# Gated experts: expert numbers in a PSUM bank, tiny scalar operations as tensor ones, gate masks and sums spread over the chunk in two halves

**Profile.** The page is one execution under the profiler, slowest core; times in us unless marked ns, Lnnn a source line. Parts: engine busy times, 40 slices in busy tenths (PEclk is TensorE's granted clock), DMA queues, the critical chain, the costliest instruction groups (busy, mean ns, idle before and its releaser), DMA issues. The chain is left out here.

```text
span 1417.2 us, 27311 instructions
## 1 busy us (share of the span) xinstructions
PE 1216.9 (86%) x9778; PEld 882.5 (62%) x9778; DVE 1076.9 (76%) x2754; ACT 775.6 (55%) x1490; POOL 459.9 (32%) x440
## 2 busy tenths in 40 slices
PE   5888888888888864988888888888849999999996
PEld 2556666666566553766665666666637777777774
DVE  1787777777777765888888888888646887887885
ACT  3777777777677622444444444444524555555554
POOL 3011112111112112655555554555631222222222
PEclk9999999999999855999999999999969999999999
DMA  1000001100000003233322233322200100101101
GB/s 47 17 24 24 24 25 33 33 22 22 23 22 30 21 9 105 85 117 101 94 91 83 90 99 119 93 88 83 75 23 1 30 23 23 30 23 23 31 23 23
DMA packets 66743, 69.17 MB, mean 49 GB/s; under 512 B 22704, under 2 KB 40880, under 8 KB 66608
## 3 DMA queue, kind: packets, MB, share of 16 engines
q1 hardware_dynamic: 66608, 67.42, 16.2%
HBM read 54.55 MB, written 12.85 MB: 48 GB/s over the span
## 5 line engine op out<-in xcount | busy, mean ns | idle before, releaser
L843 POOL TENSOR_TENSOR hl<-hg,hh 128x512 fp32r<-128x512 f32 x176 | 235.3, 1341 | 188.8 <-ACT hh L944 187.7
L944 ACT CAST hh<-hg 128x512 fp32r<-128x512 f32 x256 | 155.3, 617 | 219.6 <-DVE hg L1012 219.6
L1012 DVE SCALAR_TENSOR_TENSOR hg<-psH,gs 128x512 f32<-128x512 f32 x256 | 173.1, 681 | 52.2 <-PE psH L906 42.7
L1303 ACT ACTIVATE sg<-psgate 128x512 f32<-128x512 f32 x144 | 85.8, 596 | 152.3 <-PE psup L1257 152.3
L913 PE MATMUL psOut<-hh,Wouth 128*128 128x512 f32 x256 | 109.5, 428 | 52.6 <-POOL hl L843 36.2
L1348 DVE TENSOR_TENSOR tu<-sg,psup 128x512 f32<-128x512 f32 x128 | 87.8, 686 | 72.4 <-ACT sg L1303 72.4
L427 PE MATMUL psP<-ident,PR 128*128 128x128 f32 x512 | 93.2, 310 | 42.6 <-ACT PR L525 42.6
L1235 POOL TENSOR_TENSOR hl<-hg,hh 128x512 fp32r<-128x512 f32 x48 | 62.1, 1294 | 200.1 <-ACT hh L1310 200.1
L285 POOL TENSOR_TENSOR rstd<-vare,minus_half 128x4 f32<-128x4 f32 x16 | 16.3, 1018 | 305.7 <-DVE vare L666 305.7
L441 PEld LDWEIGHTS psO<-VB,PT 128*64 128x64 f32 x2048 | 77.3, 143 | 58.5 <-ACT PT L519 29.7
L519 ACT COPY PT<-psP 128x512 f32<-128x512 f32 x128 | 74.7, 584 | 63.8 <-PE psP L427 63.8
(11 more groups left out here) (201 smaller groups left out, 3082.0 us busy)
## 6 DMA issues: line engine op xcount, KB each, us to landing
gs<-gate_rows SPq DMA_DIRECT2D x128, 256.0 KB, 4.2
xr<-x_rows SPq DMA_DIRECT2D x32, 256.0 KB, 2.6
xin<-in_x SPq DMA_DIRECT2D x32, 128.0 KB, 2.9
x_rows<-x1s SPq DMA_DIRECT2D x16, 256.0 KB, 2.9
x_rows<-x2s SPq DMA_DIRECT2D x16, 256.0 KB, 2.0
out<-x3s SPq DMA_DIRECT2D x32, 128.0 KB, 2.5
wts<-in_ctx SPq DMA_DIRECT2D x32, 64.0 KB, 2.9
ids<-in_itok_BxS2xS SPq DMA_DIRECT2D x32, 64.0 KB, 2.5
```

Source lines behind the costliest of these rows:

```text
L843: pool.tensor_tensor(hl[:, u % 4], hg[:, u % 4], hh[:, u % 4].bitcast(F32), ALU.subtract).then_inc(lo_made["gpsimd"], 1)
L944: act.copy(hh[:, u % 4], hg[:, u % 4]).then_inc(hi_made, 1)
L1012: stt(hg[:, u % 4], psH[u % HELD][:], 0.0, gs[:, u // 2], ALU.max, ALU.mult).then_inc(gated, 1)
```

**Starting point.**

- time, median of 3 runs: 1418.74 us (1418.4 to 1420.01)
- profiled execution: its own time, its span: 1419.0 us, 1417.2 us
- busy in the span: PE, PEld, DVE, ACT, POOL: 1216.9, 882.5, 1076.9, 775.6, 459.9 us
- one chunk of the gated stage (701.7 to 732.5 us): PE, DVE, ACT, POOL busy: 26.35, 26.16, 14.05, 17.32 of 30.8 us
- gate products between 620 and 1000 us: 199
- the tiny scalar operations of the gated stage: 0.16 us each, two a chunk

**Computes.**

```python
def _L0_xattn_ref(x, weights, ensembles, proj_in, proj_out):   # x [128,64,128], weights and ensembles [128,64,64]
    E = proj_in.shape[0]                                       # 8 experts, 256 hidden each
    h = relu(einsum('edi,bsi->bsed', proj_in, x))
    o = einsum('eid,bsed->bsei', proj_out, h)
    onehot = one_hot(ensembles, E)
    gate = einsum('bks,bkse->bse', weights, onehot)            # per token: the sum of the weights with this expert's number
    return einsum('bsei,bse->bsi', o, gate)

x = layernorm(x + attention(x))
x = layernorm(x + _L0_xattn_ref(x, ctx, itok, ...))
x = layernorm(x + ffn(x))                                      # softmax router, 2 of 16 experts, and a shared one
```

**Change tried.**

- The expert numbers of the next chunk, copied by ScalarE from integers to floats, go to a PSUM bank (`idsP`) instead of SBUF. The bank comes from the ring of projections, which has three banks instead of four.
- The eight masks stand behind units 1, 3, 5, 6, 8, 9, 10 and 11 instead of 0 to 7, the two sums behind 7 and 12 instead of 4 and 8.
- The gates are turned, copied, stored and spread in two halves of four experts (`A g0` at unit 8, `A g1` at unit 13) instead of all at unit 10.
- GpSimd makes the low parts of units 0, 1, 2, 4, 5, 6, 8, 9, 11, 12, 14, VectorE the others.
- Tiny operations with a scalar (in all three stages) become tensor operations with a constant tile, and the selection of the two best probabilities becomes a subtraction.

```diff
-                    ts(nmean[:], mv[:, :, 0:1], -1.0, None, ALU.mult).then_inc(var_made, 1)
-                    ts(vare[:], mv[:, :, 1:2], EPS, None, ALU.add).then_inc(var_made, 1)
+                    tt(nmean[:], mv[:, :, 0:1], k.minus_one[:], ALU.mult).then_inc(var_made, 1)
+                    tt(vare[:], mv[:, :, 1:2], k.eps[:], ALU.add).then_inc(var_made, 1)
...
-GATED = Plan([[], [], [], ["F oT"], [], [], [], [], [], ["F xT"], ["A gT"], ["F rt"], [], [], [], ["F cT"]])
-POOL1 = (0, 1, 2, 3, 4, 5, 6, 7, 8, 11, 14)
-HELD = 4
+POOL1 = (0, 1, 2, 4, 5, 6, 8, 9, 11, 12, 14)
+GATED = Plan([[], [], [], ["F oT"], [], [], [], [], ["A g0"], ["F xT"], [], ["F rt"], [], ["A g1"], [], ["F cT"]])
+HELD = 3
+MASK_AT = {1: 0, 3: 1, 5: 2, 6: 3, 8: 4, 9: 5, 10: 6, 11: 7}
+TOTAL_AT = {7: 0, 12: 1}
...
-        idsf = sb("idsf", [P, TC, L])
-        GT = sb("GT", [E1, CW])
+        GT = [sb(f"GT{half}", [HALF, CW]) for half in range(2)]
+        idsP = ps("numbers", [P, TC, L])
...
-            def spread_gates(c):
+            def spread_gates(c, half):
...
-                if m >= 1:
-                    for e in range(E1):
-                        sp.wait_ge(spread[e], 16 * m)
-                sp.dma_start(k.gate_rows[:], GT[:]).then_inc(GT_stored, 16)
-                sp.wait_ge(GT_stored, 16 * m + 16)
-                for e in range(E1):
+                mine = range(HALF * half, HALF * half + HALF)
+                for e in mine:
+                    wait(sp, spread[e], 16 * m)
+                sp.dma_start(k.gate_rows[HALF * half:HALF * half + HALF], GT[half][:]).then_inc(GT_stored[half], 16)
+                sp.wait_ge(GT_stored[half], 16 * m + 16)
+                for e in mine:
                     wait(sp, gated, U1 * c + 2 * e + 2)
                     sp.dma_start(gs[:, e], k.gate_rows[e].partition_broadcast(P)).then_inc(spread[e], 16)
...
+                if c < NCH - 1:
+                    spread_gates(c, 0)
                 if c >= 1:
                     sp.wait_ge(x2_made, 2 * c)
                     sp.dma_start(k.x2_rows[c - 1], x2s[:]).then_inc(x2_kept, 16)
                 if c < NCH - 1:
-                    spread_gates(c)
+                    spread_gates(c, 1)
...
-                    bank = psH[u % HELD]
+                    bank = psH[(U1 * c + u) % HELD]
...
-                        act.copy(idsf[:], ids[:, nxt]).then_inc(ids_made, 1)
-                    if u == 10 and prepare:
+                        act.copy(idsP[:], ids[:, nxt]).then_inc(ids_made, 1)
+                    if u in (9, 14) and prepare:
...
-                    stt(wm[:, :, e % HALF], idsf[:], float(e), wts[:, nxt], ALU.is_equal, ALU.mult
+                    stt(wm[:, :, e % HALF], idsP[:], float(e), wts[:, nxt], ALU.is_equal, ALU.mult
                         ).then_inc(masked, 1)
...
-                    if place == 2 and prepare and u in (HALF, E1):
-                        total(u // HALF - 1)
-                    if place == 2 and prepare and u < E1:
-                        mask(u)
+                    if place == 2 and prepare and u in TOTAL_AT:
+                        total(TOTAL_AT[u])
+                    if place == 2 and prepare and u in MASK_AT:
+                        mask(MASK_AT[u])
...
-                            own.add(dve.match_replace(pr1[:, t], mx8[:, t], pr0[:, t], -BIG))
+                            own.add(dve.match_replace(pr1[:, t], mx8[:, t], pr0[:, t], 0.0))
...
-                        own.add(stt(cw[:], pr1[:, :, 0:E2], -BIG, pr0[:, :, 0:E2], ALU.is_le, ALU.mult))
+                        own.add(tt(cw[:], pr0[:, :, 0:E2], pr1[:, :, 0:E2], ALU.subtract))
```

More of the change, by code:

```diff
@@ L762, in gated_experts @@
         masked = sem("gates_masked")
-        GT_stored = sem("gates_stored")
+        GT_stored = [sem(f"gates_stored{half}") for half in range(2)]
         ids_made = sem("expert_numbers_as_float")
@@ L795, in load @@
                         sp.dma_start(dst[L * b2:L * b2 + L, par], tokens[b2]).then_inc(gates_loaded[par], 16)
-            def spread_gates(c):
+            def spread_gates(c, half):
                 m = c + 1
-                b, n = GATED.at(c, "A gT")
+                b, n = GATED.at(c, f"A g{half}")
                 sp.wait_ge(emptied[b], n)
-                if m >= 1:
-                    for e in range(E1):
-                        sp.wait_ge(spread[e], 16 * m)
-                sp.dma_start(k.gate_rows[:], GT[:]).then_inc(GT_stored, 16)
-                sp.wait_ge(GT_stored, 16 * m + 16)
-                for e in range(E1):
+                mine = range(HALF * half, HALF * half + HALF)
[4 more added lines that the diff above has]
+                for e in mine:
                     wait(sp, gated, U1 * c + 2 * e + 2)
@@ L878, in item @@
                             last = pe.transpose(bank[:, P * t:P * t + P], oT[:, P * t:P * t + P], ident[:])
-                    elif name == "A gT":
-                        pe.wait_ge(masked, PICKS * (c + 2))
+                    elif name in ("A g0", "A g1"):
+                        half = int(name[-1])
+                        pe.wait_ge(masked, PICKS * (c + 1) + (HALF + 1) * (half + 1))
                         for t in range(TC):
-                            last = pe.transpose(bank[0:E1, P * t:P * t + P], G[:, t], ident[:])
+                            last = pe.transpose(bank[0:HALF, P * t:P * t + P], G[:, t, HALF * half:HALF * half + HALF],
+                                                ident[:])
                     elif name == "F xT":
@@ L960, in body @@
                         wait(act, masked, PICKS * (c + 1))
-                        act.copy(idsf[:], ids[:, nxt]).then_inc(ids_made, 1)
-                    if u == 10 and prepare:
-                        wait(act, GT_stored, 16 * (c + 1))
-                        bank, done = copied("A gT")
-                        act.copy(GT[:], bank[0:E1]).then_inc(done, 1)
+                        act.copy(idsP[:], ids[:, nxt]).then_inc(ids_made, 1)
+                    if u in (9, 14) and prepare:
+                        half = (9, 14).index(u)
+                        wait(act, GT_stored[half], 16 * (c + 1))
+                        bank, done = copied(f"A g{half}")
+                        act.copy(GT[half][:], bank[0:HALF]).then_inc(done, 1)
                     if u == 10 and finish:
@@ L1011, in gate @@
                     dve.wait_ge(hidden, g + 1)
-                    stt(hg[:, u % 4], psH[u % HELD][:], 0.0, gs[:, u // 2], ALU.max, ALU.mult).then_inc(gated, 1)
+                    stt(hg[:, u % 4], psH[g % HELD][:], 0.0, gs[:, u // 2], ALU.max, ALU.mult).then_inc(gated, 1)
                 def low(u):
@@ L1034, in total @@
                     dve.wait_ge(masked, PICKS * (c + 1) + (HALF + 1) * half + HALF)
-                    if half == 0 and c >= 0:
-                        b, n = GATED.at(c - 1, "A gT")
+                    if c >= 0:
+                        b, n = GATED.at(c - 1, f"A g{half}")
                         dve.wait_ge(emptied[b], n)
@@ L1408, in setup @@
     k.ident = ctx.enter_context(nc.sbuf_tensor("ident", [P, P], F32))
-    k.minus_half = ctx.enter_context(nc.sbuf_tensor("minus_half", [P, TC, 1], F32))
+    k.minus_half, k.minus_one, k.eps = (ctx.enter_context(nc.sbuf_tensor(n, [P, TC, 1], F32))
+                                        for n in ("minus_half", "minus_one", "eps"))
     made = ctx.enter_context(nc.semaphore("identity_made"))
@@ L1414, in _ @@
             pool.memset(k.minus_half[:], -0.5).then_inc(made, 1)
+            pool.memset(k.minus_one[:], -1.0).then_inc(made, 1)
+            pool.memset(k.eps[:], EPS).then_inc(made, 1)
             pool.memset(k.ident[:], 0.0).then_inc(made, 1)
-            pool.wait_ge(made, 2)
+            pool.wait_ge(made, 4)
             pool.affine_select(out=k.ident[:], in_=k.ident[:], compare_op=ALU.not_equal, fill=1.0, base=0,
                                pattern=[[-1, P]], channel_multiplier=1).then_inc(made, 1)
-            pool.wait_ge(made, 3)
+            pool.wait_ge(made, 5)
     return k
```

**Outcome.**

| | before | after |
|---|---|---|
| time, median | 1418.57 us (4 runs, 1416.27 to 1420.01) | 1375.65 us (4 runs, 1375.07 to 1376.8) |
| profiled execution: its own time, its span | 1419.0, 1417.2 us | 1375.07, 1373.3 us |
| first and last gate product start | 555.6, 1036.4 us | 553.2, 992.8 us |

The changed kernel is faster by 42.9 us: ratio 0.97, 95% interval 0.9683 to 0.9717. The spans of the two profiled executions differ by 43.9 us. The first and last gate product lie 480.8 us apart before and 439.6 after, so 41.2 us come from inside the gated stage, 41.2 / 16 = 2.6 us a chunk; another 2.4 us are an earlier first gate product, as the first half of the gates is turned (from 547.0 us, where all were turned from 549.1) before the second is summed (from 548.4).

What follows compares the result with a forecast made beforehand. In the gated stage neither VectorE nor TensorE is full and each waits for the other, VectorE falling behind first. 2.4 us less 0.5 gives 1.9 us a chunk, 30 us over 16 chunks: 1389 us, range 1362 to 1414.

Steps and rivals of the forecast that it cites:

- the likeliest case of 1389: Whole kernel: 1.9 us a chunk saved in the gated stage, 30 us over 16 chunks, giving 1389 us.
- A mask keeps to about 390 ns: VectorE's masks, gated stage: about 390 ns against a mean of 742, removing 8 x 0.35, or 2.8 us a chunk.
- 2.4 us become time: Gated stage: of 2.8 us VectorE saves a chunk, 2.4 shorten it; softmax and output-copy waits and TensorE's 25 us remain.
- The new places take 3 us out of the crowded first ten units: Gated stage: moving masks and sums takes about 3 us out of the first ten units.
- the sum: Gated stage: 2.4 us gained less 0.5 us added TensorE work gives 1.9 us a chunk, 30 us over 16 chunks.
- the last six units stay nearly as they were: Gated stage: the new places leave the last six units of a chunk nearly unchanged; no size given.
- GpSimd no longer has nine low parts in a row: GpSimd in the gated stage: the new units break up nine consecutive low parts; no separate size given.
- About 0.5 us more of TensorE a chunk: TensorE in the gated stage: four more turning matmuls and one more copy cost some 0.5 us a chunk.
- Three banks instead of four cost little: Projection ring: one bank fewer costs little, since TensorE adds a unit three behind its projection anyway.
- The tiny operations are off the path: The tiny operations take 0.16 us each and are off the path.
- The way to the other side: GpSimd stretches VectorE's low parts 3, 7 and tiny operations 3 us a chunk; plus 0.5 TensorE: 1427 us; slower, chance 0.08.

**Why the prediction was right, and where two of its steps failed.**

**Main cause.** The gain of 42.9 us is TensorE's waits going away: in 360 us of the gated stage (620 to 980 us) they fall from 48.8 us (26.8 for low parts of GpSimd, 12.9 for those of VectorE, 9.1 for the output copy) to 13.4. Waits of TensorE, total us, times and longest us, first the kernel before, then the kernel after:

```profile
PE psOut L913 <- POOL hl L843: 26.8, 24, 1.5
PE psOut L913 <- DVE hl L1019: 12.9, 13, 1.1
PE aux L878 <- ACT oT L949: 9.1, 10, 0.9
...
PE aux L887 <- DVE G L1045: 8.9, 25, 0.4
PE aux L901 <- DVE cw L1109: 3.3, 13, 0.3
PE psOut L919 <- POOL hl L847: 0.8, 1, 0.8
PE aux L882 <- ACT oT L955: 0.4, 1, 0.4
```

With 188 and 207 gate products in that stretch, at 16 a chunk, that is 4.2 and 1.0 us a chunk: 3.1 us less. Less some 0.35 us for the added turning matmuls this is near the 2.6 us by which a chunk became shorter. The larger share is carried by the spreading of masks and sums over the chunk and the turning of the gates in two halves, the smaller by the shorter masks. With the expert numbers in PSUM alone the kernel took 1402.76 us, 15.8 less than before; the new places and halves (with the tiny operations, which have the same length) on top of that took it to 1368.08, another 34.7; and the new division of low parts between GpSimd and VectorE gave 7.6 back, to 1375.65. Each part is worth more beside the others: undone singly, the numbers in PSUM cost 23.2 us (1398.86), the places 25.9 (1401.56), the halves 24.4 (1400.09), which is more than 42.9 together.

The halves are more than a helper of the places. With the numbers in PSUM and the new division of low parts, but neither places nor halves, the kernel took 1416.76 us; the halves alone took it to 1401.56 (15.2 less), the places alone to 1400.09 (16.7 less), both to 1375.65 (41.1 less). With the halves alone a usual chunk takes 29.76 us in the trace, without them 30.43, and the router's first maximum on VectorE comes 0.67 us sooner after the layer norm's aggregation (11.16 us against 11.82): with one turning ScalarE copies the turned gates right before the router's input, with halves a unit earlier, which would explain it. Over 16 chunks that is some 11 of the 15.2 us; the rest is not accounted for, and the tiny operations differ between the first of these four kernels and the others.

**The time**, 1375.65 us, lies in the range of 1362 to 1414, 13 us below the likeliest case of 1389. That it lies in the range is in part luck. Point by point:

- *A mask keeps to about 390 ns with the numbers in PSUM, which removes 2.8 us of VectorE a chunk.* Right, but for the size by some 20 ns: 411 ns in the mean, at most 418, against 742, so 8 x 0.33 = 2.6 us.
- *Of these, 2.4 us become time.* This step failed. In the old order the shorter masks alone gave 15.8 / 16 = 1.0 us a chunk, and TensorE's waits for low parts stayed at 37.0 us in 360, against 39.7 before. With all else changed, numbers back in SBUF made the masks 3.3 us a chunk longer and the kernel 23.2 / 16 = 1.5 us a chunk slower. So in either order under half of VectorE's time became time of the kernel, where the forecast took 2.4 of 2.8.
- *The new places take 3 us out of the crowded first ten units.* The right cause, but the sum gives it no term: only the masks' 2.8 us stand there. Nor do the last six units stay nearly as they were: they take over two masks and a sum, some 2.0 us. With masks and sums back at their old places 4.2 us passed from the gate product of unit 4 to that of unit 5, more than TensorE's lead leaves for it, and the kernel took 1401.56 us, 25.9 more than the full change. The halves, which the forecast counted as a cost alone, carry a share of their own. The sum came near because these omissions and the step before offset each other, which is luck.
- *GpSimd no longer has nine low parts in a row* was counted as help. This step failed, the sign was wrong: with the old units and all else changed the kernel took 1368.08 us, 7.6 us less than the full change, and TensorE waited 0.6 us in 360 for GpSimd. With the new division VectorE makes low parts, with two SBUF operands, at times when GpSimd is at work: they take 837 ns in the mean against 727, and the sums behind them come later (8.9 us of TensorE's waits against 4.9).
- *About 0.5 us more of TensorE a chunk* for the second turning: some 0.35 us, from its first matmul to the next projection.
- *Three banks instead of four cost little.* Right as far as the runs show: with the numbers in PSUM alone no projection waited for a gate product; only with the new division of low parts at the old places did 12 projections in 360 us wait, 0.3 us each with one turning and 0.2 with the halves. No run had the numbers in PSUM and four banks.
- *The tiny operations are off the path.* Their lengths stayed, 156 ns before and 154 after, and the other two stages, where nothing but these operations changed, took 0.7 us more (up to the first mask) and, with the tail of the gated stage, 0.3 less (from the last gate product). No run took them out alone in the gated stage.
- *The way to the other side*, low parts 3 and 7 and the tiny operations stretched by 3 us a chunk: the stretching of VectorE's low parts exists (up to 1442 ns), but against the old division with all else changed it is 5 x 0.11, or 0.55 us a chunk, in place of 3, and the tiny operations are not stretched.

Not tried: the two halves at the old places with the old division of low parts, so the 34.7 us are not split further there.

**What to carry to other kernels.**

Time taken off an engine counts where the consumer of its output runs dry, so look at the longest gap between two of its outputs on the path, not at its busy share: here 2.6 us of VectorE a chunk were worth 1.0, and the same masks and sums, only at other places, were worth 25.9 us of the kernel. An order may need a helper to pay in full (with the late second sum, one late store of the gates left VectorE waiting 1.9 us a chunk), so parts that look optional should be undone one at a time. Where VectorE and GpSimd both read pairs of SBUF operands, move one operand of the frequent VectorE operation to PSUM, and share work between the two engines by which instructions then overlap, not by how many come in a row on one of them.

**What the runs showed of the hardware.**

A VectorE operation with two SBUF operands waits out a GpSimd operation that is running, even one of 128x64 elements: the router's normalisation took 226 ns in the kernel before and 852 where GpSimd's low part of unit 12 was moved beside it. That kernel, with the numbers in PSUM and the new division of low parts at the old places (start us, duration us):

```profile
727.24 1.29 POOL L843 TENSOR_TENSOR hl<-hg,hh 128x512 fp32r<-128x512 f32 x1 [0.38 <-PE psOut L915]
...
727.76 0.85 DVE L1082 TENSOR_TENSOR pr<-lg,lrec 128x64 f32<-128x64 f32 x1
```

It ended 0.08 us behind GpSimd's operation, a mask of 256 elements a partition 0.28 us, a low part of 512 elements 0.55 us. It goes the other way as well. In the kernel before, low part 10 of VectorE ran from 724.56 to 725.85 us, 0.55 us past the end of the GpSimd operation it met (725.30), and GpSimd's next one, begun at 725.26, took 1.75 us instead of 1.29:

```profile
724.01 1.29 POOL L853 TENSOR_TENSOR XTl<-x2T,XTh 128x512 fp32r<-128x512 f32 x1 [2.52 <-ACT XTh L972]
725.26 1.75 POOL L843 TENSOR_TENSOR hl<-hg,hh 128x512 fp32r<-128x512 f32 x1
...
724.56 1.29 DVE L1019 TENSOR_TENSOR hl<-hg,hh 128x512 fp32r<-128x512 f32 x1 [0.93 <-ACT hh L944]
```

The sum of 1024 elements, with one SBUF operand, took 1.20 to 1.22 us in every kernel. An operand in PSUM makes a mask no longer by itself: the first four of the gated stage, made before any low part runs, took as long with both operands in SBUF, before, as with one in PSUM, after:

```profile
543.51 1.43 DVE L1029 SCALAR_TENSOR_TENSOR wm<-idsf,wts 128x256 f32<-128x256 f32 x4 [0.55 <-ACT idsf L961]
...
544.18 1.42 DVE L1036 SCALAR_TENSOR_TENSOR wm<-numbers,wts 128x256 f32<-128x256 f32 x4 [0.52 <-ACT numbers L967]
```
